# One norm chain of 96 columns per tile in place of three of 32, in a three-layer compressed interaction network

**Profile.** The page is one execution under the profiler, slowest core; times in us unless marked ns, Lnnn a source line. Parts: engine busy times, 40 slices in busy tenths (PEclk is TensorE's granted clock), DMA queues, the critical chain, the costliest instruction groups (busy, mean ns, idle before and its releaser), DMA issues.

```text
span 2037.9 us, 34374 instructions
## 1 busy us (share of the span) xinstructions
PE 1977.1 (97%) x8576; PEld 1563.8 (77%) x8576; DVE 1741.2 (85%) x6061; ACT 1584.6 (78%) x5419; POOL 1632.5 (80%) x997
## 2 busy tenths in 40 slices
PE   3799999999999999999999999999999999999997
PEld 1578877778877778777788777788777788777786
DVE  3789888889888899888899888898888898888887
ACT  1678877788777788777788777788777888777886
POOL 1688788888888888888888888887888887888887
PEclk9899999999999999999999999999999999999998
DMA  6101111011111011111011111011111011110100
GB/s 174 42 19 41 41 40 41 19 26 41 41 40 40 9 37 41 41 40 38 6 42 41 41 39 32 12 41 41 40 41 23 22 41 41 40 41 15 30 5 2
DMA packets 56890, 73.64 MB, mean 36 GB/s; under 512 B 16865, under 2 KB 26706, under 8 KB 56690
## 3 DMA queue, kind: packets, MB, share of 16 engines
q1 hardware_dynamic: 56690, 71.44, 15.0%
HBM read 69.86 MB, written 1.57 MB: 35 GB/s over the span
## 4 chain that ended last, share of the span: by engine, by line
PE 91%; ACT 5%; DMA 2%; issue 1%; POOL 1%; DVE 1%; SPq 0%; POOLq 0%; ACTq 0%; DVEq 0%
PE inner L689 27%; PE inner L691 26%; PE inner L690 26%; PE acc L641 9%; ACT products L397 3%; DMA x<-x 2%; PE acc L661 1%; ACT sq L367 1%; PE norms L649 1%; POOL wide L306 1%; ACT u L366 0%; DVE x L286 0%; POOL wide L317 0%; SPq L205 0%; SPq L201 0%
## 5 line engine op out<-in xcount | busy, mean ns | idle before, releaser
L397 ACT ACTIVATE products<-inner,xrow 128x128 f32<-128x128 f32 x4992 | 1424.6, 374 | 380.8 <-PE inner L691 372.3
L572 DVE SCALAR_TENSOR_TENSOR part<-inner,xrow,part 128x128 f32<-128x128 f32 x4608 | 1307.8, 342 | 163.7 <-PE inner L691 156.9
L689 PE MATMUL inner<-wh,ph 128*128 128x512 f32 (+1 forms) x2560 | 1094.6, 428 | 17.8 <-ACT products L397 9.6
L306 POOL TENSOR_TENSOR wide<-wide,products 128x1024 f32<-128x1024 f32 (+1 forms) x384 | 887.1, 2310 | 196.7 <-ACT products L397 186.8
L691 PE MATMUL inner<-wh,pl 128*128 128x512 f32 (+1 forms) x2560 | 990.2, 387 | 0.0
L690 PE MATMUL inner<-wl,ph 128*128 128x512 f32 (+1 forms) x2560 | 988.9, 386 | 0.0
L689 PEld LDWEIGHTS inner<-wh,ph 128*128 128x128 f32 x2560 | 482.1, 188 | 164.6 <-DVE part L572 36.9
L690 PEld LDWEIGHTS inner<-wl,ph 128*128 128x128 f32 x2560 | 482.9, 189 | 132.0 <-issue 52.2
L691 PEld LDWEIGHTS inner<-wh,pl 128*128 128x128 f32 x2560 | 481.3, 188 | 93.2
L306 POOL TENSOR_TENSOR wide<-products 128x1024 f32<-128x1024 f32 x128 | 306.9, 2398 | 151.4 <-ACT products L397 151.3
L641 PE MATMUL acc<-x,w0s 117*128 117x512 f32 (+1 forms) x448 | 231.1, 599 | 28.4 <-DVE x L286 28.4
(11 more groups left out here) (36 smaller groups left out, 628.8 us busy)
## 6 DMA issues: line engine op xcount, KB each, us to landing
x<-x SPq DMA_DIRECT2D x64, 546.0 KB
x<-x SPq DMA_DIRECT2D x32, 468.0 KB
xa<-x SPq DMA_DIRECT2D x32, 234.0 KB
xrow<-xr SPq DMA_DIRECT2D x64, 78.0 KB, 8.0
ws<-w SPq DMA_DIRECT2D x8, 512.0 KB, 15.3
out<-outb SPq DMA_DIRECT2D x96, 16.0 KB, 1.4
ws<-w SPq DMA_DIRECT2D x2, 448.0 KB, 14.9
w0s<-w0a SPq DMA_DIRECT2D x1, 351.0 KB
```

What stands on the lines that cost most here:

```text
L306: nc.gpsimd.tensor_tensor(wide[:, 0:n], before, product_pair(v, q)[:, 0:n], ALU.add).then_inc(adds, 1)
L397: ins = nc.scalar.activation(products[:, n % PRODUCT_SLOTS, cols], inner[POOL][n % ODD_SLOTS][:, cols], ACT.Copy, scale=xrow[layer - 1][:, ...
L572: ins = nc.vector.scalar_tensor_tensor(to, source, scalar, sum_, ALU.mult, ALU.add)
L689: nc.tensor.matmul(to, ph[k][:, rows], high, start=True, stop=False)
```

**Starting point.**

| quantity | value |
|---|---|
| time, median of 3 (lowest, highest) | 2038.4 us (2037.92, 2038.47) |
| profiled execution: its time, its span | 2039.68 us, 2037.9 us |
| busy: TensorE, VectorE, ScalarE, GpSimd | 1977.1, 1741.2, 1584.6, 1632.5 us |
| granted TensorE clock over the span | 0.993 |
| one tile's period, from 1301.51 to 1363.09 us | 61.58 us |
| busy in that period: TensorE, VectorE, ScalarE, GpSimd | 61.49, 53.88, 49.15, 50.90 us |
| VectorE busy in 1306.96 to 1325.33 us (18.37 us) | 12.91 us |
| VectorE busy in 1325.33 to 1345.00 us (19.67 us) | 18.33 us |
| VectorE busy in 1345.00 to 1363.09 us (18.09 us) | 17.18 us |

**Computes.**

```python
def cin_forward(x, ws, bs):                     # x: (1024, 39, 16)
    b, m, D = x.shape
    prev, logit = x, []
    for k in range(3):
        h = prev.shape[1]
        z = jnp.einsum('bmd,bhd->bdmh', x, prev).reshape(b, D, m * h)
        t = jnp.transpose(jnp.einsum('bdc,co->bdo', z, ws[k]) + bs[k], (0, 2, 1))
        t = t / jnp.sqrt(jnp.sum(t * t, axis=(-2, -1), keepdims=True))
        logit.append(t)
        prev = t
    return jnp.sum(jnp.concatenate(logit, axis=1), axis=-1)
```

**Change tried.** The squares of all three layers are summed into one tile of 3 x 32 columns. Once per tile a single matmul, square root and four-step chain make the reciprocal norms of layer 2 of the tile before, layer 0 of the next tile and layer 1 of this tile. ACT's copies with bias (`u1`, `u2`) are gone: squares and column sums read the accumulator or the scaled values, and 16 times the bias is added at the output. The turn of layer 2 now waits for layer 1's square and column sum. The division of layer 0, its rounding, and the outputs move to the tile's end.

```diff
@@ -63,21 +63,21 @@
 TURN_AT = 4
 LAYER0_AT = [10, 11, 12, 14, 15, 17, 19]
-FEATURES_AT = {2: 8, 0: 21, 1: 29}
-
-SQUARE2_AT, LAYER1_AT, SQUARE0_AT, SQUARE1_AT, HIGH0_AT = 6, {14: 0, 25: 1}, 20, 27, 30
-ROOT_AT = {2: 10, 0: 22, 1: 29}
+FEATURES_AT = 29
+
+SQUARE2_AT, LAYER1_AT, SQUARE0_AT, SQUARE1_AT, HIGH0_AT = 6, {14: 0, 25: 1}, 20, 27, 33
+ROOT_AT = 30
 Z0_DVE_AT = {8: 0, 14: 1, 20: 2, 26: 3}
 SCALE_AT = 18
 LEFT_AT = 1
 LOW1_AT = {57: 0, 99: 1}
 SUM_AT = {2: 27, 0: 78, 1: 108}
-CHAIN_AT = {2: 39, 0: 89, 1: 116}
-COLUMNS_AT = {2: 32, 0: 123, 1: 118}
-OUTPUT_AT = {2: 51, 1: 126}
-DIVIDE_AT = 97
-LOW0_AT = 124
+CHAIN_AT = 116
+DIVIDE_AT = 119
+COLUMNS_AT = {2: 32, 1: 121, 0: 131}
+OUTPUT_AT = {2: 124, 1: 126}
+LOW0_AT = 134
 ROUND2_AT = [2, 4, 6, 8, 10]
 LOW2_AT = [14, 22, 28, 38, 66]
...
@@ -122,18 +121,20 @@
         wh = sb("wh", [128, 2, FIELDS, UNITS], f32r)
         wl = sb("wl", [128, 2, FIELDS, UNITS], f32r)
         bias = sb("bias", [128, 3])
+        bias_sum = sb("bias_sum", [128, 3])
         ones = sb("ones", [128, 128])
-        ssq = sb("ssq", [128, TB])
-        usum = sb("usum", [128, TB])
-        root = sb("root", [128, TB])
-        rroot = sb("rroot", [128, TB])
-        rinv = [sb(f"rinv{k}", [128, TB]) for k in range(3)]
+        ssq = sb("ssq", [128, 3, TB])
+        root = sb("root", [128, 3 * TB])
+        rroot = sb("rroot", [128, 3 * TB])
+        rinvs = sb("rinvs", [128, 3 * TB])
+        rinv = [rinvs[:, k * TB:(k + 1) * TB] for k in range(3)]
         outb = sb("outb", [128, 3, TB])
         inner = [[bank(f"inner{e}_{n}") for n in range((EVEN_SLOTS, ODD_SLOTS)[e])] for e in (DVE, POOL)]
         acc0 = bank("acc0")
         acc12 = bank("acc12")
         norms = bank("norms")
-        nrm, quot, half = (norms[:, n * TB:(n + 1) * TB] for n in range(3))
+        nrm, quot, half = (norms[:, n * 3 * TB:(n + 1) * 3 * TB] for n in range(3))
+        usum = [None] + [norms[:, (8 + k) * TB:(9 + k) * TB] for k in (1, 2)]
         PARTS = [(n * FIELDS // len(ROUND2_AT), (n + 1) * FIELDS // len(ROUND2_AT)) for n in range(len(ROUND2_AT))]
...
@@ -186,6 +187,12 @@
                 return 0 if isinstance(i, int) and i == 0 else i * 3 - 2
             return i * 3 + layer + 1 - last
+        def out_no(layer, i, last=False):
+
+            if layer == 0:
+                return 0 if i == 0 else i * 3 - 1
+            return i * 3 + 2 * layer - 1 - (last and layer == 2)
+
         def mac_no(i, v, m):
             return i * MACS + v * FIELDS + m
@@ -260,18 +267,19 @@
                     sp.wait_ge(macs, i * MACS)
                     sp.wait_ge(products_ready, i * PAIRS * GROUPS)
                 load_xrow(sp, 1, i)
-                if not first:
-                    store(sp, 2, i - 1, evac_no(2, i - 1))
                 if i + 2 < TILES:
                     next_x0(i + 2)
                 if not last:
                     sp.wait_ge(macs, mac_no(i, 2, 0))
                     sp.wait_ge(products_ready, (i * PAIRS + 2) * GROUPS)
                     load_xrow(sp, 0, i + 1)
-                    store(sp, 0, i + 1, evac_no(0, i + 1))
-                store(sp, 1, i, evac_no(1, i, last))
-                if last:
-                    store(sp, 2, i, evac_no(2, i, last))
+                if not first:
+                    store(sp, 2, i - 1, out_no(2, i - 1))
+                store(sp, 1, i, out_no(1, i))
+                if not last:
+                    store(sp, 0, i + 1, out_no(0, i + 1))
+                else:
+                    store(sp, 2, i, out_no(2, i, last))
             tile(0, first=True)
             for i in range(1, TILES - 1):
...
@@ -347,28 +356,24 @@
                 cols = slice(h * PAIR, (h + 1) * PAIR)
                 act.wait_ge(turned, i * PAIRS + h + 1)
-                wait(act, summed[1], i)
                 wait(act, pl_ready[1], i * 2 + h - 1)
-                wait(act, sq_ready, evac_no(1, i - 1) + 1 if not isinstance(i, int) or i > 0 else 0)
-                nc.scalar.activation(u1[:, cols], acc12[:, cols], ACT.Identity, bias=bias[:, 1:2]
-                                     ).then_inc(u1_ready, 1)
                 nc.scalar.activation(ph[1][:, cols], acc12[:, cols], ACT.Identity, bias=bias[:, 1:2]
                                      ).then_inc(ph_ready[1], 1)
             def square1(i, e):
-                act.wait_ge(u1_ready, i * 2 + 2)
+                act.wait_ge(turned, i * PAIRS + 2)
+                act.wait_ge(pl_ready[1], i * 2 + 2)
                 wait(act, ssq_ready, e)
-                nc.scalar.activation(sq[:], u1[:], ACT.Square).then_inc(sq_ready, 1)
+                nc.scalar.activation(sq[:], acc12[:], ACT.Square, bias=bias[:, 1:2]).then_inc(sq_ready, 1)
             def square2(i, e):
                 act.wait_ge(scaled_ready, i + 1)
-                wait(act, summed[2], i)
-                nc.scalar.activation(u2[:], sq[:], ACT.Identity, bias=bias[:, 2:3]).then_inc(u2_ready, 1)
-                nc.scalar.activation(sq[:], sq[:], ACT.Square, bias=bias[:, 2:3]).then_inc(sq_ready, 1)
-
-            def square_root(e):
-                act.wait_ge(nrm_ready, e + 1)
-                wait(act, chain, e * CHAIN)
+                wait(act, ssq_ready, e)
+                nc.scalar.activation(sq[:], scaled[:], ACT.Square, bias=bias[:, 2:3]).then_inc(sq_ready, 1)
+
+            def square_root(c):
+                act.wait_ge(nrm_ready, c + 1)
+                wait(act, chain, c * CHAIN)
                 nc.scalar.activation(root[:], nrm, ACT.Sqrt).then_inc(root_ready, 1)
             def left0(i):
...
@@ -449,26 +450,27 @@
                 return ap.rearrange("p (b d) -> p b d", d=COLS)
             def over_columns(t):
-                return t[:].unsqueeze(2).to_broadcast([128, TB, COLS])
+                return t.unsqueeze(2).to_broadcast([128, TB, COLS])
             def scale(i, e):
                 dve.wait_ge(turned, (i + 1) * PAIRS)
-                wait(dve, ssq_ready, e)
-                nc.vector.tensor_tensor(by_columns(sq[:]), by_columns(acc12[:]), over_columns(rinv[1]), ALU.mult
+                wait(dve, sq_ready, e)
+                wait(dve, summed[2], i)
+                nc.vector.tensor_tensor(by_columns(scaled[:]), by_columns(acc12[:]), over_columns(rinv[1]), ALU.mult
                                         ).then_inc(scaled_ready, 1)
-            def square_sum(e):
+            def square_sum(layer, e, c):
                 dve.wait_ge(sq_ready, e + 1)
-                wait(dve, nrm_ready, e)
-                nc.vector.tensor_reduce(ssq[:], by_columns(sq[:]), AX.X, ALU.add).then_inc(ssq_ready, 1)
-
-            def norm_step(n, layer, e):
+                wait(dve, nrm_ready, c)
+                nc.vector.tensor_reduce(ssq[:, layer, :], by_columns(sq[:]), AX.X, ALU.add).then_inc(ssq_ready, 1)
+
+            def norm_step(n, c):
                 if n == 0:
-                    dve.wait_ge(root_ready, e + 1)
+                    dve.wait_ge(root_ready, c + 1)
                 else:
-                    dve.wait_ge(chain, e * CHAIN + n)
+                    dve.wait_ge(chain, c * CHAIN + n)
                 if n == 0:
                     ins = nc.vector.reciprocal(rroot[:], root[:])
                 elif n == 1:
@@ -476,12 +478,12 @@
                 elif n == 2:
                     ins = nc.vector.scalar_tensor_tensor(half, quot, -0.5, rroot[:], ALU.mult, ALU.mult)
                 else:
-                    ins = nc.vector.scalar_tensor_tensor(rinv[layer][:], half, 1.5, rroot[:], ALU.add, ALU.mult)
+                    ins = nc.vector.scalar_tensor_tensor(rinvs[:], half, 1.5, rroot[:], ALU.add, ALU.mult)
                 ins.then_inc(chain, 1)
-            def divide(i, e):
-
-                dve.wait_ge(chain, (e + 1) * CHAIN)
+            def divide(i, c):
+
+                dve.wait_ge(chain, (c + 1) * CHAIN)
                 wait(dve, ph_ready[0], i)
                 wait(dve, pl_ready[0], i)
                 nc.vector.scalar_tensor_tensor(by_columns(acc0[:]), by_columns(acc0[:]), bias[:, 0:1],
@@ -510,18 +512,20 @@
                     nc.vector.tensor_reduce(outb[:, 0, :], by_columns(acc0[:]), AX.X, ALU.add).then_inc(out_ready, 1)
                     return
                 if layer == 1:
-                    dve.wait_ge(u1_ready, i * 2 + 2)
+                    dve.wait_ge(turned, i * PAIRS + 2)
                 if layer == 2:
-                    dve.wait_ge(u2_ready, i + 1)
-                source = u1 if layer == 1 else u2
-                nc.vector.tensor_reduce(usum[:], by_columns(source[:]), AX.X, ALU.add).then_inc(summed[layer], 1)
-
-            def output(layer, i, e):
-
-                dve.wait_ge(chain, (e + 1) * CHAIN)
+                    dve.wait_ge(scaled_ready, i + 1)
+                source = acc12 if layer == 1 else scaled
+                nc.vector.tensor_reduce(usum[layer], by_columns(source[:]), AX.X, ALU.add).then_inc(summed[layer], 1)
+
+            def output(layer, i, c):
+
```

(81 more changed lines are left out.)

**Effect.** Run time went up by 1.1%.

The changed kernel takes 2060.9 us (median of 4 runs, 2060.2 to 2062.1) where the kernel before, run beside it, takes 2038.2. The ratio is 1.0113 with a 95% interval of 1.0095 to 1.013: it is slower by 23 us. Its profiled execution took 2060.9 us with a span of 2059.1 us; the granted clock is 0.994 beside 0.993.

What follows compares the result with a forecast made beforehand. TensorE was taken to set the pace: 0.35 + 0.42 - 0.11 = 0.66 us gained per tile, 21 us over 32 tiles, less about 5 us for VectorE and under 1 for start and end, giving 2022 us (2014 to 2036).

Steps and rivals of the forecast that it cites:

- TensorE sets the pace and stalled behind ScalarE's copy: Around step 6: TensorE, busy 61.49 of 61.58 us per tile, runs out of product buffers; dropping the copy should end 0.35 us.
- two norm matmuls fewer give back about 0.31 us per tile: TensorE's stream: dropping two of three norm matmuls gains 0.42 us per tile, less 0.11 for the wider one that stays.
- All gains together: TensorE per tile: 0.35 + 0.42 - 0.11 = 0.66 us gained, 21 us over 32 tiles.
- The 0.11 us charged for the wider norm matmul: The norm matmul that stays has 64 more columns; at 0.86 us for 512 columns in two passes, about 0.11 us.
- the packed work at the tile's end costs only 0.1 to 0.2 us per tile: VectorE's wide chain, division, outputs, sums and rounding within some 18 multiply-adds: 0.1 to 0.2 us per tile, about 5 in all.
- arrives less late at this point than before: VectorE at the tile's end: less late because the division and one chain left earlier steps, so only 0.1 to 0.2 us charged.
- The strongest way to a slower kernel: Tile's end: VectorE falls over three buffers behind, TensorE stalls 1.2 us per tile, time near 2056 us; slower overall given 0.09.

**Why the prediction was wrong.**

The forecast was 2022 us, a gain; the changed kernel took 2060.9 where the kernel before took 2038.2. The main cause is VectorE's work packed at the tile's end. TensorE runs out of the buffers that VectorE empties and stalls there for 1.31 us per tile: from the norm matmul behind step 29 of a tile's forty to step 39 it needs 14.08 us on the mean where it needed 12.77. Against that stand 0.62 us per tile gained elsewhere. The period rises by 0.70 us, which over 31 periods is 22 of the 23 us measured.

- **That TensorE sets the pace and stalled behind ScalarE's copy** was right. With the copies dropped alone the kernel took 2030.7 us beside 2038.7. The term was too large: 0.35 us per tile was forecast, and the period fell by 0.24. About 0.10 comes back at the norm matmul next to that stall: the next inner matmul starts 0.24 us after it without the stall (1359.36 to 1359.60), and started 0.14 us after it behind the stall (1304.12 to 1304.26).
- **That two norm matmuls fewer give back about 0.31 us per tile** was right in direction and somewhat too small. All gains together are 0.62 us where 0.66 was forecast; after the 0.24 us of the copies 0.38 is left, which is worked out as a difference and was not measured by itself. The 0.11 us charged for the wider norm matmul did not show: from its start to the second matmul behind it 0.45 us passed before (1338.98 to 1339.43) and 0.46 after (1476.45 to 1476.91). One term too large and one too small: that their sum fits so well is luck.
- **That the packed work at the tile's end costs only 0.1 to 0.2 us per tile, since VectorE "arrives less late at this point than before"** is the step that failed. It was 1.31 us. The argument was that the division and a chain taken out of the earlier steps leave VectorE less behind. But VectorE had hardly any lateness there to lose: before the change it already waits 0.29 us for ScalarE two multiply-adds behind the division (1334.34). The column sum that opens the stretch starts 1.88 us ahead of the norm matmul before and 1.82 us ahead after. With the copies dropped alone, the division still in its old place, VectorE already waits 0.21 us for ScalarE's square at that sum and starts it 1.83 us ahead; with the division moved away it waits 0.20. Work taken out of the earlier steps thus saved nothing here, and the work put into the later ones made VectorE 2.0 us later, of which about 0.7 did not become stall.
- **The strongest way to a slower kernel**, TensorE stalling 1.2 us per tile because VectorE falls more than its buffers behind, with 2056 us, is what happened. The profile of before held the numbers for it: VectorE was busy for 18.33 of 19.67 us and 17.18 of 18.09 us in the two stretches of the tile without layer 0's matmuls, and for 12.91 of 18.37 us in the one with them. These shares hid the order inside a stretch: the 17.18 of 18.09 us that the forecast went by begin at 1345.00, when the chain of layer 1 and what follows it (1339.77 to 1345.14) were all but over.

Two pieces of the packed work were measured by themselves, each against a kernel that differs in it alone. With layer 0 given its own early chain again the kernel took 2034.5 us; moving its division alone back to the tile's end made that 2054.8, so the division's place is worth 20 us (0.68 us per tile). With the reciprocal of the wide chain taken over 32 columns in place of 96, the rest left out, the changed kernel took 2048.3 us in place of 2060.9: the longer reciprocal is worth 13 us. A column sum of 0.59 us added to the packed stretch of the changed kernel cost 18.6 us, and the same one added earlier, at multiply-add 60 where VectorE waits for TensorE, nothing that can be told from noise. What the late square root (0.33 us of waiting per tile) and the second output cost was read from the trace only.

What the chain gained in total work was real: reciprocals went from 32.9 to 25.6 us in all, and VectorE's busy time from 1741.2 to 1735.4 us. It was taken off steps where VectorE waits for TensorE and put on steps where TensorE waits for VectorE.

**What to carry to other kernels.**

When several small chains are merged into one, the merged chain can start only when the last of its inputs is there, so all that hangs on it moves to one place; ask of that place how many microseconds of lateness the buffers still take, not how busy the engine is on the mean. Work taken away from an engine where it idles earns nothing, and "it will be less late" needs a check in the timeline that it was late at all, and that it does not wait for another engine there. Here the half of the change that shortens ScalarE's block pays by itself (2030.7 us), and no kernel with a merged chain was faster than that, not even the one that merges layers 2 and 1 alone (2034.5 us).

**What the runs showed of the hardware.**

VectorE's reciprocal grows much faster with its columns than the other steps of the chain: from 0.343 us at 32 columns to 0.754 at 96, 6.4 ns per column, where the three other steps of that chain grew from 0.190 or 0.181 to 0.257 or 0.249 us, about 1.05 ns per column. The Trainium skill, "VectorE: DVE Perf Modes", section "First, the fixed hardware budget", says that the reciprocal is done by iterative divide operations with a repeat count of 8. The trace fits that in kind: a column of the reciprocal costs about six times a column of a plain step.

A stall of TensorE costs more than its idle time. After the wait that ended at 1481.18 in the changed kernel the second matmul started 0.34 us later (1481.52), not 0.23, and the same 0.34 us follow the start at 1303.32 before the change (1303.66). The Trainium skill, "TensorE: Matmul & The Clock Gate", section "Step-by-step: what each phase is for", says that the load of the next weights is pulled ahead of matmuls in flight. The trace fits that: behind a wait, the weight load and its matmul are recorded starting together, at 1481.18, with nothing loaded ahead; the second load starts 0.11 us later, and its matmul 0.23 us after that. The loads' rows in the timeline of the changed kernel:

```profile
1481.18 0.19 PEld L699 LDWEIGHTS inner<-wh,ph 128*128 128x128 f32 x1 [0.65 <-DVE part L579]
1481.29 0.19 PEld L700 LDWEIGHTS inner<-wl,ph 128*128 128x128 f32 x1
```

The bracket also shows how to read such a row: 0.65 us of idle time on the load's side, ended by VectorE's multiply-add that set the buffer free.
